# Routing stage of a graph layer: TensorE in steps of four products, further apart in tiles, with one signal per step

**Profiler page.** How to read it: one execution, slowest core, us unless ns; L and a number is a source line. 1 busy time by engine, 2 the same in 40 slices (tenths; PEclk the granted TensorE clock), 3 DMA queues, 4 the chain that set the end, 5 groups by cost and what they waited for, 6 DMA issues and landing times. The chain is left out here.

```text
span 2448.0 us, 34230 instructions
## 1 busy us (share of the span) xinstructions
PE 1957.9 (80%) x8605; PEld 1477.1 (60%) x8606; DVE 1496.6 (61%) x3056; ACT 591.5 (24%) x1504; POOL 1268.8 (52%) x1251
## 2 busy tenths in 40 slices
PE   5886788888778777777776566649999999999995
PEld 3564455555455545444444455548878878878884
DVE  8873899999899998889888577722212112212121
ACT  4542222222112121111111033312222222222221
POOL 5255777777777777777777247742222222222221
PEclk8998788899998988889888786769999999999997
DMA  8554555555555454554444166533232332232324
GB/s 278 184 197 143 147 153 144 143 146 149 140 142 144 134 144 134 139 138 134 133 133 129 50 192 196 178 103 71 35 68 36 70 68 36 39 65 39 67 35 125
DMA packets 170257, 293.97 MB, mean 120 GB/s; under 512 B 30330, under 2 KB 128740, under 8 KB 169380
## 3 DMA queue, kind: packets, MB, share of 16 engines
q0 software_dynamic: 71312, 179.36, 29.5%
q1 hardware_dynamic: 83468, 87.27, 11.5%
q10 hardware_dynamic: 15368, 26.22, 3.2%
HBM read 217.79 MB, written 81.35 MB: 122 GB/s over the span
## 5 line engine op out<-in xcount | busy, mean ns | idle before, releaser
L843 POOL DMA_INDIRECT hbuf<-table,recb x847 | 809.5, 956 | 261.9 <-issue 253.4
L907 PE MATMUL psum<-msg,ident 128*128 128x256 f32 x1840 | 444.3, 391 | 103.3 <-DVE msg L1093 103.2
L1532 POOL DMA_INDIRECT acc<-yo,id_now x104 | 161.6, 1554 | 641.8 <-DVE yo L1805 614.5
L907 PEld LDWEIGHTS psum<-msg,ident 128*128 128x128 f32 x1840 | 351.8, 195 | 205.0 <-DVE msg L1093 148.7
L1595 PE MATMUL psum<-f_xT,fw 128*128 128x256 f32 x1664 | 385.6, 391 | 30.0 <-issue 14.6
L1595 PEld LDWEIGHTS psum<-f_xT,fw 128*128 128x128 f32 x1664 | 326.2, 197 | 82.2 <-issue 19.0
L1605 PE MATMUL psum<-fw,hT 128*128 128x256 f32 x1664 | 367.8, 379 | 0.0
L1646 ACT ACTIVATE hT<-psum,fb 128x256 f32<-128x256 f32 x416 | 195.0, 473 | 603.9 <-PE psum L1595 543.3
L1605 PEld LDWEIGHTS psum<-fw,hT 128*128 128x128 f32 x1664 | 312.3, 190 | 40.1
L1082 DVE SCALAR_TENSOR_TENSOR prod<-psum,hd 128x1024 f32<-128x1024 f32 x230 | 280.2, 1218 | 13.9 <-PE psum L898 8.0
L1085 DVE TENSOR_REDUCE al<-prod 128x32 f32<-128x1024 f32 x230 | 280.6, 1220 | 7.9
(11 more groups left out here) (324 smaller groups left out, 2241.0 us busy)
## 6 DMA issues: line engine op xcount, KB each, us to landing
xr<-xs SPq DMA_DIRECT2D x53, 260.0 KB, 2.8
hbuf<-table,recb POOLq DMA_INDIRECT x847
fw<-in_w ACTq DMA_DIRECT2D x12, 1024.0 KB, 7.2
table<-tab SPq DMA_DIRECT2D x49, 136.0 KB, 2.1
hd<-hperm ACTq DMA_DIRECT2D x49, 136.0 KB, 2.5
recs<-rec ACTq DMA_DIRECT2D x3, 2216.0 KB, 8.3
xnd<-xn SPq DMA_DIRECT2D x49, 128.0 KB, 2.7
xrow<-xnd SPq DMA_DIRECT2D x49, 128.0 KB, 2.4
```

The lines of the kernel that those rows point to most:

```text
L843: pool.indirect_dma_start(hbuf[:, b, s, :], None, table, bass.IndirectOffsetOnAxis(ap=rec_i[:, b, s, REC // 2 - 1:REC // 2], axis=0)).then ...
L907: mm = pe.matmul(AC[:, 0:C], ident[:], msg[:, k % MR, s, :], start=(k == 0 and s == 0), stop=False, skip_group_check=True)
L1532: pool.indirect_dma_start(acc, bass.IndirectOffsetOnAxis(ap=id_now[:, r:r + 1], axis=0), yo[:, r, :], None, compute_op=ALU.add).then_inc(s ...
```

**Old kernel.**

| | before |
|---|---|
| median of three executions | 2448.83 us |
| the profiled execution, its own time | 2449.8 us |
| its span in the profile | 2448.0 us |
| routing stage, first load to last scatter's landing | 1408 to 1621 us of the span |
| stretch 1420 to 1570 us: VectorE busy | 115.4 of 150 us |
| the same stretch: TensorE / GpSimd busy | 107.3 / 97.7 us |

**Computes.**

```python
xn = _layernorm(x)
x = x + gnn(xn, src, dst, edge_attr) + mix(xn)      # mix ends in q2 @ (kv @ W_out), a 256x256 product per node
u = _layernorm(x)                                    # input of the routing
logits = u @ Wr + br                                  # 8 experts
top_p, top_idx = top_k(softmax(logits), 2)
x = x + sum over the two experts of weight * expert(_layernorm(u))   # expert: 256 -> 1024 -> gelu -> 256
```

**Patch.** TensorE's products move to tiles t-2 (mix), t-5 (transpose of u) and t-7 (logits); VectorE's step takes the logits of tile t-8 where it took those of t-6. QT has two banks and qT three buffers. The last product of each step raises the one signal `pe_step`; ScalarE and VectorE wait for the number of the step that holds their product.

```diff
-            qT = sb("qT", [P, 2, C], ctx=rf)
+            qT = sb("qT", [P, 3, C], ctx=rf)
-            QT, MX, UT, LG, RK = bank[0], bank[1:3], bank[3], bank[4:6], bank[6]
+            QT, MX, UT, LG, RK = (bank[0], bank[7]), bank[1:3], bank[3], bank[4:6], bank[6]
-            LAG = 6
+            MIX, TURN, LOGIT, LAG = 2, 5, 7, 8
...
-                        after(sp, q_mm, t - QR + 1)
+                        after(sp, pe_step, t - QR + 1)
...
# TensorE
                     for t in range(NT + LAG + 1):
                         if t < NT:
                             pe.wait_ge(ld_q[t % QR], 16 * (t // QR + 1))
-                            after(pe, qt_ready, t)
+                            after(pe, qt_ready, t - 1)
                             for o in range(2):
-                                mm = pe.transpose(QT[:, P * o:P * o + P], qrow[:, t % QR, P * o:P * o + P], ident[:])
-                            mm.then_inc(q_mm, 1)
-                        s = t - 1
+                                mm = pe.transpose(QT[t % 2][:, P * o:P * o + P], qrow[:, t % QR, P * o:P * o + P], ident[:])
+                        s = t - MIX
                         if 0 <= s < NT:
                             pe.wait_ge(qt_ready, s + 1)
                             after(pe, x2_ready, s - 1)
...
-                            mm.then_inc(mix_mm, 1)
-                        s = t - 4
+                        s = t - TURN
                         if 0 <= s < NT:
                             pe.wait_ge(u_ready, s + 1)
                             after(pe, ut_ready, s)
...
-                            mm.then_inc(u_mm, 1)
-                        s = t - 5
+                        s = t - LOGIT
                         if 0 <= s < NT:
                             pe.wait_ge(ut_ready, s + 1)
                             after(pe, lg_used, s - 1)
...
-                            mm.then_inc(lg_mm, 1)
+                        if t < NT + LOGIT:
+                            mm.then_inc(pe_step, 1)
...
# ScalarE
-                            act.wait_ge(q_mm, t + 1)
-                            after(act, mix_mm, t - 1)
-                            act.copy(qT[:, t % 2, :], QT[:, 0:C]).then_inc(qt_ready, 1)
+                            act.wait_ge(pe_step, t + 1)
+                            act.copy(qT[:, t % 3, :], QT[t % 2][:, 0:C]).then_inc(qt_ready, 1)
...
-                        s = t - 4
+                        s = t - TURN
                         if 0 <= s < NT:
-                            act.wait_ge(u_mm, s + 1)
-                            after(act, lg_mm, s - 1)
+                            act.wait_ge(pe_step, s + TURN + 1)
...
# VectorE
-                            v.wait_ge(mix_mm, f + 1)
+                            v.wait_ge(pe_step, f + MIX + 1)
...
-                            after(v, u_mm, m - 1)
+                            if m > 1:
+                                v.wait_ge(pe_step, m - 2 + TURN + 1)
...
-                            v.wait_ge(lg_mm, k + 1)
+                            v.wait_ge(pe_step, k + LOGIT + 1)
```

More of the change, by code:

```diff
@@ L1419, in gps_kernel @@
             id_now = sb("id_now", [P, 2], I32, ctx=rf)
-            (ld_wr, c_dve, q_mm, qt_ready, mix_mm, a_used, x2_ready, var_ready, sd_ready, u_ready, u_mm, ut_ready, lg_mm,
+            (ld_wr, c_dve, pe_step, qt_ready, a_used, x2_ready, var_ready, sd_ready, u_ready, ut_ready,
              lg_used, cnt_ready, cnt_mm, ex_in, ex_out, place_ready, tmpl_ready, info_ready, st_tail, st_x2) = (
                 sem("r_" + s, rf) for s in (
-                    "ld_wr", "c_dve", "q_mm", "qt_ready", "mix_mm", "a_used", "x2_ready", "var_ready", "sd_ready", "u_ready",
-                    "u_mm", "ut_ready", "lg_mm", "lg_used", "cnt_ready", "cnt_mm", "ex_in", "ex_out", "place_ready",
+                    "ld_wr", "c_dve", "pe_step", "qt_ready", "a_used", "x2_ready", "var_ready", "sd_ready", "u_ready",
+                    "ut_ready", "lg_used", "cnt_ready", "cnt_mm", "ex_in", "ex_out", "place_ready",
                     "tmpl_ready", "info_ready", "st_tail", "st_x2"))
@@ L1551, in _ @@
                             for o in range(2):
-                                mm = pe.matmul(MX[s % 2][:, 0:C], qT[:, s % 2, P * o:P * o + P], kvo[:, o, :], start=(o == 0), stop=(o == 1))
-                            mm.then_inc(mix_mm, 1)
-                        s = t - 4
+                                mm = pe.matmul(MX[s % 2][:, 0:C], qT[:, s % 3, P * o:P * o + P], kvo[:, o, :], start=(o == 0), stop=(o == 1))
+                        s = t - TURN
                         if 0 <= s < NT:
```

**Estimate beforehand.** The prediction took GpSimd's queue of scatters and gathers to set the end of the routing stage from its first batch on. It summed 2448.8 + 35 (gathers) + 15 (early steps) = 2499 us, range 2476 to 2520.

**Effect.** Slower: a run takes 2.4% more time than it did.

The kernel became slower: 2507.15 us, median of 8 executions, against 2447.12 us (8 executions of the kernel before, three of them those of the table above). The ratio is 1.024, 95% interval 1.022 to 1.0261. The profiled execution has a span of 2497.9 us, 49.9 us more than before. At 2499.64 us it is one of the faster ones, so about 10 of the 60 us between the medians stand in no trace.

A forecast was written before the change was run, and what follows sets the result against it.

The forecast's parts named there:

- GpSimd's round sets the stage, and the next batch waits for the sixth gather and not the fourth: Routing stage, from its first batch on: two gathers more, 7.8 us per batch, taken as 7 us; five batches, +35 us.
- VectorE's step waits for all of TensorE's step: Steps ahead of the first batch: 12 of 3.3 us replace 10 of 2.16 us, 18 us, taken as +15 us.
- The loop comes from the merged signal, told through the mix addition alone: VectorE, ScalarE, TensorE: the merged signal closes a loop; before, VectorE needed only the previous step's mix product; about 3.3 us.
- The loop counts only ahead of the first batch: Routing stage: the closed loop was charged only to steps ahead of the first batch, +15 us, with nothing for later batches.
- Nothing is gained from fewer signals: Signals of the products: those removed wait on no path of their own and TensorE's work stays the same; no term.
- The strongest way to the other side: GpSimd's queue has slack, steps stay at 2.16 us: only two more steps, 4.3 us, 2453 us; within 0.5% had chance 0.10.
- the five intervals: Routing stage: five batches carry gathers, each taken as 7 us longer, +35 us.
- the early steps: VectorE's steps ahead of the first batch: 12 of 3.3 us in place of 10 of 2.16 us, +15 us.

**Why the prediction was right in its time, and where a step missed.**

The main cause of the 60 us (2507.15 against 2447.12 us) is lost slack, in two places. The longer batch lag, 8 steps in place of 6, makes VectorE need GpSimd's gathers two tiles deeper into the round that its last batch started. And VectorE, ScalarE and TensorE now wait for each other in turn, once per tile. Each was taken away alone and both together: with the gathers issued one batch earlier the kernel took 2482.5 us; with VectorE freed from waiting for the whole of TensorE's current step (the mix product's own signal and a third buffer of u) it took 2488.9 us; with both, 2459.3 us, ratio 1.0039. So about 48 of the 60 us go with these two, and about 12 us are left. In the profiled execution with both, the last scatter came 11.1 us later than before: 5.8 us of it ahead of the first batch, which now has two further steps, and 5.2 us in five intervals of 28.5 us between batches in place of 27.5. There VectorE waited for scatters to free their rows (15.1 us in all) and for TensorE's mix product (17.1 us); neither wait was taken away in a run.

- *GpSimd's round sets the stage, and the next batch waits for the sixth gather and not the fourth: two gathers more, 7.8 us, taken as 7 us for each of five intervals, +35 us.* Near in size, but right in its path only in part. The intervals grew from 27.5 to 35.9 us, 8.4 us each, 41.8 us in all, in the profiled executions. The chain of waits passed through the sixth gather in one round of five only. In the others it left GpSimd's round at the third, fourth or fifth gather and ended with one to three turns through VectorE, ScalarE and TensorE; in one, the fifth gather landed 6.4 us after issue, and one turn of 3.9 us came before the routing. A turn took 3.4 to 4.0 us, about what lies between two gathers (3.9 us), so the sum came out nearly the same; to that extent it was luck. That the later gathers suffice by themselves is shown with VectorE freed from the whole step: the intervals were still 35.2 us, 7.7 us over before, and the sixth gather was the last in three rounds of five.
- *Advice that fits:* the Trainium skill, page "DMA: Bandwidth & Descriptors", section "Rules for kernel authors", says to issue a DMA early and wait on its semaphore late. The trace agrees: gathers one batch earlier took VectorE's waits for them from 62.6 to 0.4 us.
- *VectorE's step waits for all of TensorE's step, which makes a step 3.3 us in place of 2.16 us, +15 us ahead of the first batch.* Right in size: 3.32 us per step, and the first scatter 11.7 us later, or 14.3 us counted from VectorE's first addition of a mix product (1416.27 us before, 1413.70 after).
- *The loop comes from the merged signal, told through the mix addition alone.* This step missed a link. With the mix product's signal given back, and nothing else, the kernel still took 2502.7 us and its early steps 2.9 us. The instruction behind the addition waited for the same step, because moving the transpose of u to t-5 with two buffers leaves no free buffer until then. A third buffer opened it: steps of 2.2 us, and 2488.9 us in all. So part of the loop is not in the signal but in the distance. With the mix signal and early gathers in place, the same buffer took the time from 2470.0 to 2459.3 us.
- *Advice that fits:* the Trainium skill, page "Perfetto Trace Analysis", section "Optimization Strategy", takes a gap that repeats on the engine that should be full as a possible sign of too few buffers. The trace agrees: with the mix signal alone VectorE stood still ahead of the write of u 14 times, 12.0 us in all, and with the third buffer no wait of u was left.
- *The loop counts only ahead of the first batch.* Incomplete. While the gathers were late, opening the loop shortened the intervals by only 0.7 us, although its turns lay on the chain in four rounds of five. With the gathers early, the loop itself held the batches 31.8 us apart, and VectorE's waits for the logit products rose from 17.0 to 54.8 us. It lay hidden behind the gathers.
- *Nothing is gained from fewer signals, as none of them was waited for on its own account.* No run tells this apart.
- *The strongest way to the other side, later batches keeping their pace thanks to slack in GpSimd's queue.* It did not happen: GpSimd waited 2.8 us for routing after its first batch before, and 44.5 us afterwards.

The sum, 2499 us, lies 8 us under the median; the profiled execution took 2499.6 us. Of the terms, as the traces have them, the five intervals were too small by 7 us and the early steps too large by about 1 to 3 us; the prediction took no account of a slow landing of single gathers or of TensorE's lower clock.

**What to carry to other kernels.**

When more tiles are put between the products of a pipeline, move the buffers and the prefetches by the same distance; here the consumers' buffers and the gathers stayed, and the distance was taken from them. When several signals become one at the end of a step, ask for each waiter whether the last product of that step depends on something that the waiter itself starts in the step before: if so, the engines run one after the other. And when two such limits lie close together, undoing one shows only a part: 24.6 us for the gathers alone and 18.2 us for the loop alone, 47.9 us for both. Undo both, and then each alone.

**What the runs showed of the hardware.**

Gathers of one form landed 2.7 to 6.5 us after issue in the kernel after, median 3.2 us. The slow ones on the chain of waits there were issued 2.4 to 3.1 us after SyncE issued a load of expert weights (1024 KB): loads at 1470.09, 1502.86, 1549.50 and 1582.03 us, gathers at 1472.91, 1506.00, 1552.18 and 1584.39 us that took 5.8, 4.3, 5.1 and 6.4 us. The pairing is seen in all four; that the load delays the gather was not tested.

TensorE's granted clock in the same stretch of time varied between kernels that do the same products there. From 1420 to 1445 us its mean was 0.93 with the change, so mostly the high level (2.4 GHz), and 0.59, mostly the low one (1.2 GHz), with the mix signal and the early gathers. In both kernels the engine had stood idle for 2.9 us ahead of a pair of transposes of u (at 1422.70 and at 1425.59 us), and that pair took 0.66 us. With the change the clock was back at 1.00 from 1430 to 1445 us and a pair took 0.41 us; with the mix signal and the early gathers it stayed at 0.50, each pair took 0.66 us and each step 3.5 us. Why it came back in one kernel and not in the other, no run shows. A run that removes waits can so lose part of its gain: with the mix signal and early gathers the first scatter came at 1462.5 us, later than with the early gathers alone (1460.5 us), by 0.7 us when counted from VectorE's first addition of a mix product.
